# A graph transformer layer on eight cores: bv by a broadcast load, and new engine orders in start-up and attention

## The edit

Four things. bv is loaded as a broadcast to all partitions by the queue of the large loads; its row, the row of ones, the product and the copy are gone. ScalarE rounds Wq's chunk 0 after the first affine map and chunks 1 and 2 after the third. VectorE makes the statistics of tiles 2 and 3 before the second raw copy. The other orders of TensorE, VectorE, ScalarE and GpSimd are moved about by one to a few places.

```diff
 PE_ORDER = ...
-    ... ("U", 0, 5), ("U", 0, 8), ("U", 0, 11), ("S", 0, 1),
+    ... ("U", 0, 5), ("U", 0, 8), ("S", 0, 1), ("U", 0, 11),
-    ... ("U", 1, 5), ("S", 1, 1), ("P", 1, 0), ("R", 0, 2),
+    ... ("U", 1, 5), ("S", 1, 1), ("R", 0, 2), ("P", 1, 0),
-    ... ("R", 1, 1), ("C", 0, "C21"), ("R", 1, 2), ("M", 1, 1), ("R", 1, 3),
+    ... ("R", 1, 1), ("C", 0, "C21"), ("M", 1, 1), ("R", 1, 2), ("R", 1, 3),
@@ loads
             sp.dma_start(w_raw[2][:, :, :], wqkvo[2]).then_inc(w_loaded[2], 16)
+            sp.dma_start(bv_all[:, :], rows_dram[0].partition_broadcast(P)).then_inc(bv_loaded, 16)
             sp.dma_start(bo_all[:, :], rows_dram[1].partition_broadcast(P)).then_inc(bo_loaded, 16)
@@ ScalarE
-            act.dma_start(bv_row, rows_dram[0:1, :]).then_inc(bv_row_loaded, 16)
-            def take_bv():
-                act.wait_ge(bv_spread, 1)
-                act.activation(bv_all[:, :], lin[KC - 1], ACT.Copy).then_inc(bv_ready, 1)
             first_hi(0, 0)
+            wq_hi_of(0)
             first_hi(0, 1)
             first_hi(0, 2)
+            wq_hi_of(1)
+            wq_hi_of(2)
             first_hi(0, 3)
-            wq_hi_of(0)
-            take_bv()
-            wq_hi_of(1)
             first_raw(0, 2)
             first_raw(0, 3)
-            wq_hi_of(2)
             wq_hi_of(3)
...
@@ VectorE
-            dve.memset(ones_row, 1.0).then_inc(ones_filled, 1)
             nx_raw(0, 0)
             first_lo(0, 0)
-            nx_raw(0, 1)
-            first_lo(0, 1)
             wq_lo_of(0)
             ln_stats(2)
             ln_stats(3)
             ln_aggr(2)
             ln_aggr(3)
+            nx_raw(0, 1)
             ln_eps(2, 4)
-            wq_lo_of(2)
+            first_lo(0, 1)
+            first_lo(0, 2)
             ln_norm(2)
             ln_norm(3)
-            first_lo(0, 2)
-            first_lo(0, 3)
+            wq_lo_of(2)
             wq_lo_of(3)
             nx_raw(1, 0)
+            nx_raw(1, 1)
+            first_lo(0, 3)
             first_lo(1, 0)
-            nx_raw(1, 1)
...
-            dve.wait_ge(bv_ready, 1)
+            dve.wait_ge(bv_loaded, 16)
+            mask_and_shift(0, 0)
             take_v(0, 0)
-            mask_and_shift(0, 0)
...
@@ TensorE
-                            if c == 0 and m == KC - 1:
-                                pe.wait_ge(bv_ready, 1)
...
             token_transposes(0, range(2))
-            pe.wait_ge(ones_filled, 1)
-            pe.wait_ge(bv_row_loaded, 16)
-            pe.matmul(lin[KC - 1], ones_row, bv_row, start=True, stop=True).then_inc(bv_spread, 1)
             first_queries(0, range(FIRST_CHUNKS))
```

More of the change, by code:

```diff
@@ L162, in adj_layer @@
             mask = sb("mask", [P, NT, NODES], U8)
-            bv_row, ones_row = probT[0:1, 0].rearrange("p h n -> p (h n)"), expd[0:1, 0].rearrange("p t n -> p (t n)")
             nxT_hi, nxT_raw, nxT_lo = [nx_hi0, nx_hi1], [nx_raw0, nx_raw1], [nx_lo0, nx_lo1]
@@ L233, in adj_layer @@
         w_split = [None] + [sem(f"w{c}_split") for c in "kvo"]
-        mask_loaded, cols_loaded, bv_row_loaded, bo_loaded, b2_loaded = (
-            sem(f"{n}_loaded") for n in ("mask", "cols", "bv_row", "bo", "b2"))
-        ones_filled, bv_spread, bv_ready = sem("ones_filled"), sem("bv_spread"), sem("bv_ready")
+        mask_loaded, cols_loaded, bv_loaded, bo_loaded, b2_loaded = (
+            sem(f"{n}_loaded") for n in ("mask", "cols", "bv", "bo", "b2"))
         filled, ident_done = sem("filled"), sem("ident_done")
@@ L424, in _ @@
             weight_lo(1, slice(0, KC // 2))
-            fill_neg(0)
             rstd_of(0, TILES, NT, TILES)
             weight_lo(3, slice(0, KC))
+            fill_neg(0)
             bias_x(0)
+            fill_neg(1)
+            fill_neg(2)
             bias_x(1)
@@ L431, in _ @@
             bias_x(3)
-            fill_neg(1)
             w2_lo_of(0)
             bias_x(4)
-            fill_neg(2)
             bias_x(5)
@@ L441, in _ @@
             w1_lo_a(0)
-            w2_lo_of(1)
             rstd_of(1, 2, 3, 3)
+            rstd_of(1, 3, 4, 4)
             fill_neg(3)
-            rstd_of(1, 3, 4, 4)
             w1_sums(1)
             rstd_of(1, 4, 5, 5)
+            w2_lo_of(1)
+            w1_lo_s(1)
+            w1_lo_a(1)
+            rstd_of(1, 5, 6, 6)
             bias_x1(4)
-            w1_lo_a(1)
-            w1_lo_s(1)
-            rstd_of(1, 5, 6, 6)
+            t1_sum(4)
+            bias_x1(5)
             rstd_of(1, 6, 7, 7)
             t3_sum(4)
-            t1_sum(4)
-            t1_sum(5)
             rstd_of(1, 7, 8, 8)
             t3_sum(5)
+            t1_sum(5)
+            t3_sum(6)
             t1_sum(6)
-            bias_x1(5)
-            t3_sum(6)
             t1_sum(7)
@@ L628, in _ @@
             first_hi(1, 1)
+            first_raw(1, 2)
             first_hi(1, 2)
             first_hi(1, 3)
-            first_raw(1, 2)
             first_raw(1, 3)
@@ L634, in _ @@
             take_q(0, 0)
+            weight_hi(2)
             take_q(0, 1)
-            weight_hi(2)
             take_q(0, 2)
+            affine(0, nxT_hi, nx_hi_done)
             weight_hi(3)
-            affine(0, nxT_hi, nx_hi_done)
+            take_q(0, 3)
             affine(0, nxT_raw, nx_done)
-            take_k(0, 0)
             affine(1, nxT_hi, nx_hi_done)
@@ L644, in _ @@
             affine(2, nxT_hi, nx_hi_done)
-            take_q(0, 3)
+            take_k(0, 0)
             take_k(0, 1)
+            take_k(0, 2)
             affine(2, nxT_raw, nx_done)
+            take_k(0, 3)
             affine(3, nxT_hi, nx_hi_done)
             affine(3, nxT_raw, nx_done)
-            take_k(0, 2)
-            take_k(0, 3)
             exponent(0, 0)
@@ L659, in _ @@
             att_hi(0, 0)
+            take_k(1, 1)
             take_probT(0, 1)
-            take_k(1, 1)
             att_hi(0, 1)
+            take_q(1, 2)
+            w1_hi_a(0)
+            take_k(1, 2)
+            ln2_affine(0)
             w2_hi_of(1)
-            ln2_affine(0)
+            ln2_affine(1)
+            take_k(1, 3)
+            take_q(1, 3)
             ln2_hi(0)
[L666 to L670, removed]
             ln2_hi(1)
-            take_q(1, 3)
             exponent(1, 0)
@@ L675, in _ @@
             ln2_affine(2)
+            w1_hi_a(1)
             att_hi(1, 0)
             exponent(1, 1)
-            w1_hi_a(1)
-            ln2_hi(2)
             ln2_affine(3)
             w1_hi_s(1)
+            ln2_hi(2)
             ln2_hi(3)
@@ L685, in _ @@
             ln2_affine(4)
+            gelu(0, "C11")
+            h_hi_of(0, "C11")
+            ln2_affine(5)
             ln2_hi(4)
-            gelu(0, "C11")
-            ln2_affine(5)
-            h_hi_of(0, "C11")
             gelu(0, "C21")
@@ L694, in _ @@
             ln2_hi(5)
+            ln2_hi(6)
             snap(1, 0)
-            ln2_hi(6)
+            t_hi_of(0)
             ln2_hi(7)
-            t_hi_of(0)
             t_hi_of(1)
@@ L712, in _ @@
             gelu(1, "C22")
+            gelu(1, "C21")
             h_hi_of(1, "C22")
-            gelu(1, "C21")
             gelu(1, "C12")
@@ L944, in _ @@
             ln_stats(5)
+            ln_stats(6)
             ln_aggr(4)
             ln_aggr(5)
-            ln_stats(6)
+            ln_aggr(6)
+            ln_stats(7)
+            ln_aggr(7)
             weight_lo(1, slice(KC // 2, KC))
-            ln_stats(7)
-            ln_aggr(6)
-            ln_aggr(7)
             ln_eps(TILES, NT)
@@ L961, in _ @@
             nx_lo(3)
-            dve.wait_ge(bv_ready, 1)
+            dve.wait_ge(bv_loaded, 16)
+            mask_and_shift(0, 0)
             take_v(0, 0)
-            mask_and_shift(0, 0)
             take_v(0, 1)
+            take_v(0, 2)
             normalise(0, 0)
-            take_v(0, 2)
             take_v(0, 3)
@@ L983, in _ @@
             mask_and_shift(1, 0)
+            ln2_norm(2)
             residual(0, 3)
-            ln2_norm(2)
             normalise(1, 0)
@@ L989, in _ @@
             take_v(1, 1)
+            ln2_norm(3)
             mask_and_shift(1, 1)
-            ln2_norm(3)
             take_v(1, 2)
@@ L994, in _ @@
             normalise(1, 1)
+            take_v(1, 3)
+            residual(1, 0)
+            ln2_var(4)
             ln2_lo(2)
-            residual(1, 0)
-            take_v(1, 3)
             ln2_lo(3)
-            ln2_var(4)
             ln2_norm(4)
@@ L1004, in _ @@
             residual(1, 2)
+            ln2_norm(5)
             ln2_var(6)
-            ln2_norm(5)
             residual(1, 3)
@@ L1015, in _ @@
             ln2_lo(6)
+            add(1, "C11")
             ln2_lo(7)
-            add(1, "C11")
             t2_sum()
```

## The computation

```python
def _L0_gnn_ref(x, adj_mask, ...):         # x (128, 64, 512) f32, 8 heads of 64, D_FF = 2048
    nx = _layernorm(x, ln1_g, ln1_b)
    q, k, v = nx @ Wq + bq, nx @ Wk + bk, nx @ Wv + bv      # per head
    scores = jnp.einsum('bqhd,bkhd->bhqk', q, k) / np.sqrt(HEAD_DIM)
    scores = jnp.where(adj_mask[:, None, :, :], scores, NEG)
    attn = jax.nn.softmax(scores, axis=-1)
    out = jnp.einsum('bhqk,bkhd->bqhd', attn, v).reshape(B, S, H)
    x = x + out @ Wo + bo
    nx = _layernorm(x, ln2_g, ln2_b)
    return x + jax.nn.gelu(nx @ W1 + b1, approximate=False) @ W2 + b2
```

## Baseline

| | |
|---|---|
| time, median of 3 runs | 294.7 us (294.69 to 295.14) |
| profiled execution, its own time | 295.08 us |
| its span on the slowest core | 293.5 us (cores: 292.3 to 293.5) |
| TensorE busy | 281.0 us (96%) |
| VectorE / ScalarE / GpSimd busy | 160.8 / 145.0 / 132.4 us |
| TensorE, 0 to 12.1 us | 4.14 us busy |
| TensorE, 12.1 to 28 us | 15.85 of 15.9 us |
| TensorE, 28 to 46 us; VectorE there | 18.00 and 16.56 of 18 us |
| TensorE, 80 to 120 us | 39.52 of 40 us |
| granted clock in all of these | 1.00 |

### Its profile

The page is one execution under the profiler, slowest core; times in us unless marked ns, Lnnn a source line. Parts: engine busy times, 40 slices in busy tenths (PEclk is TensorE's granted clock), DMA queues, the critical chain, the costliest instruction groups (busy, mean ns, idle before and its releaser), DMA issues.

```text
span 293.5 us, 5225 instructions; the slowest of 8 cores (292.3 to 293.5 us)
## 1 busy us (share of the span) xinstructions
PE 281.0 (96%) x1774; PEld 232.1 (79%) x1774; DVE 160.8 (55%) x228; ACT 145.0 (49%) x224; POOL 132.4 (45%) x103
## 2 busy tenths in 40 slices
PE   0999999999999999999999999999999999999995
PEld 0599888888888788878888888888888888888884
DVE  2678998763517997576936244243252342432453
ACT  2655941544660396566855354364454354542400
POOL 1215691085160322667396732934754556353000
PEclk9999999999999999999999999999999999999999
DMA  6996000400004000000114004005013031020034
GB/s 175 312 270 223 1 2 0 145 2 0 2 4 107 0 2 2 1 2 1 35 39 128 15 2 143 1 0 145 0 31 113 2 95 49 2 73 0 0 109 180
DMA packets 5932, 17.73 MB, mean 60 GB/s; under 512 B 785, under 2 KB 1169, under 8 KB 5394
## 3 DMA queue, kind: packets, MB, share of 16 engines
q1 hardware_dynamic: 5760, 17.37, 19.5%
q10 hardware_dynamic: 146, 0.02, 0.1%
HBM read 15.29 MB, written 2.10 MB: 59 GB/s over the span
## 4 chain that ended last, share of the span: by engine, by line
PE 91%; DVE 5%; DMA 1%; issue 1%; ACT 0%; DVEq 0%; ACTq 0%
PE lin L89 8%; PE lin L91 7%; PE lin L90 7%; PE ps_out L89 5%; PE ps_r L89 5%; PE ps_r L91 5%; PE ps_out L90 5%; PE ps_r L90 5%; PE ps_out L91 5%; PE ps_x L89 5%; PE ps_x L91 5%; PE ps_x L90 5%; PE ps_z L91 3%; PE ps_z L90 3%; PE ps_z L89 3%; PE lin L1106 2%
## 5 line engine op out<-in xcount | busy, mean ns | idle before, releaser
L883 DVE TENSOR_TENSOR x<-ps_r,x 128x512 f32<-128x512 f32 x30 | 20.7, 691 | 56.6 <-PE ps_r L91 56.6
L590 ACT ACTIVATE snaps<-ps_x 128x512 f32<-128x512 f32 x21 | 12.6, 599 | 37.4 <-PE ps_x L91 37.4
L873 DVE TENSOR_TENSOR h_lo<-h_lo_raw,h_hi 128x512 fp32r<-128x512 f32 x32 | 22.9, 721 | 11.0 <-ACT h_hi L612 11.0
L407 POOL TENSOR_TENSOR w_lo<-w_lo_raw,w_hi 128x1024 fp32r<-128x1024 f32 x7 | 16.8, 2400 | 26.6 <-ACT w_hi L561 26.6
L412 POOL TENSOR_TENSOR w_lo<-w_lo_raw,w_hi 128x1024 fp32r<-128x1024 f32 x8 | 19.2, 2396 | 15.6 <-ACT w_hi L565 15.6
L605 ACT ACTIVATE h_lo_raw<-h_lo_raw,cols 128x512 f32<-128x512 f32 x21 | 15.2, 724 | 22.2 <-DVE h_lo_raw L868 22.2
L89 PE MATMUL ps_out<-w_hi,h_lo 128*128 128x512 f32 x64 | 25.0, 390 | 0.1
L90 PE MATMUL ps_out<-w_lo,h_hi 128*128 128x512 f32 x64 | 24.9, 389 | 0.0
L91 PE MATMUL ps_out<-w_hi,h_hi 128*128 128x512 f32 x64 | 24.9, 389 | 0.0
L334 POOL TENSOR_TENSOR rstd<-var_eps,minus_half 128x1 f32<-128x1 f32 (+2 forms) x12 | 8.9, 740 | 33.1 <-DVE var_eps L842 26.4
L89 PE MATMUL ps_r<-w_hi,h_lo 128*128 128x512 f32 x60 | 23.5, 391 | 0.0
(11 more groups left out here) (189 smaller groups left out, 774.2 us busy)
## 6 DMA issues: line engine op xcount, KB each, us to landing
w_lo_raw<-in_w SPq DMA_DIRECT2D x16, 512.0 KB, 5.4
x<-in_x SPq DMA_DIRECT2D x8, 256.0 KB, 10.2
out<-x SPq DMA_DIRECT2D x7, 256.0 KB, 2.0
wq_lo_raw<-in_wqkvo SPq DMA_DIRECT2D x1, 1024.0 KB, 8.7
wk_lo_raw<-in_wqkvo SPq DMA_DIRECT2D x1, 1024.0 KB, 11.8
wv_lo_raw<-in_wqkvo SPq DMA_DIRECT2D x1, 1024.0 KB, 14.8
wo_lo_raw<-in_wqkvo SPq DMA_DIRECT2D x1, 1024.0 KB, 18.6
bo_all<-in_rows SPq DMA_DIRECT2D x1, 256.0 KB, 16.8
```

The costliest lines, as they stand in the source:

```text
L407: pool.tensor_tensor(w1_lo[n % 2][:, 4:8], w1_raw[n % 2][:, 4:8], w1_hi[n % 2][:, 4:8].bitcast(F32), ALU.subtract).then_inc(w1s_split, 1)
L590: act.activation(snaps[:, j], ps_x[:, :], ACT.Copy).then_inc(snap_done[j], 1)
L873: dve.tensor_tensor(lo, raw, hi.bitcast(F32), ALU.subtract).then_inc(h_split[c], 1)
L883: dve.tensor_tensor(x[:, tile], acc_bank(n, tile), x[:, tile], ALU.add).then_inc(acc_added, 1)
```

## Measured

Change in run time: -0.39%.

| | before | after |
|---|---|---|
| time, median of 14 runs | 295.19 us | 294.07 us |
| ratio, with its 95% interval | | 0.9961 (0.9953 to 0.9969) |
| profiled execution, its own time | 295.08 us | 294.32 us |
| span of the slowest core | 293.5 us | 292.7 us |
| mean of the 8 spans | 293.0 us | 292.0 us |

The kernel is faster by 0.39%, some 1.1 us.

The account below looks back on a forecast made before the run. TensorE was taken to bound the kernel, busy 281.0 of 293.5 us. Start-up and middle gains gave 294.7 - 0.6 - 0.4 = 293.7 us, 8 times in 10 between 292.6 and 295.0.

Parts of the forecast that it names:

- TensorE bounds the kernel: Whole kernel: TensorE is busy 281.0 of 293.5 us, so time can be won only in start-up and few waits.
- The start-up gains 0.6 us: Start-up: Wq's earlier first product, worth 0.75 us, less 0.15 us for Wq's late low part, gives 0.6 us.
- The first product of Wq was to start at 10.8 us: Start-up: with rounding after one map, Wq's first product starts at about 10.8 us, 1.3 us earlier.
- The forecast's own product: Start-up: work done 1.3 us earlier at the slow pace is worth 1.3 x 0.48 / 0.85 = 0.75 us.
- the 0.15 us that it took off: Start-up: the low part of Wq's first chunk on VectorE comes some 0.3 us late, worth 0.15 us.
- The strongest rival: Start-up and attention: a 0.7 us hole delays the fast pace, costing 1.3 us, plus 0.5 us waits; 295.5 us; slower 0.11.
- The order swaps in the middle: Middle: TensorE's waits of 0.5 us for probabilities and 0.2 us for a normalised tile shrink, gaining 0.4 us.
- The broadcast of bv costs nothing: Load queue: bv's broadcast stands behind Wv's load and is needed some 10 us later, so it costs nothing.

Follow-up runs that it names:

- start-up part: Kernel before plus broadcast load of bv, ScalarE's new orders up to Wk's rounding and VectorE's up to tile 4's statistics; 294.63 us, ratio 0.9993.
- later orders alone: Kernel before with start-up and bv's product as before and every later order new; 295.13 us against 295.01 us, ratio 1.0001.

## Review

### Why the prediction was right in its sum and wrong in two of its steps

The forecast was 293.7 us from 294.7 us, 1.0 us less. Measured were 1.1 us less, 294.07 us against 295.19 us, inside the range. That the sum came out so close is partly luck: of its two terms the one in the middle was earned by something that the forecast did not name, and a third gain was not in it. The main cause: the start-up part, with the instructions for bv gone, carries the gain. With it alone on the kernel before, and bv's load moved behind Wo's, the ratio to before was 0.9958 (0.9944 to 0.9971), as good as the whole change's 0.9961. In its profiled execution about two thirds of what it wins ahead of TensorE's last product stand in the start-up (the first product of Wk, which makes the first keys, starts 0.64 us earlier) and one third in a pause of VectorE that moved to where it does no harm (0.34 us). The second part needs no new order: with bv's load alone changed, the same stretch was as short (46.44 instead of 46.77 us from the first to the third transposes of probabilities). With the later orders alone the ratio was 1.0001 (0.9991 to 1.0011).

- TensorE bounds the kernel, and time can be won only in the start-up and in the few waits. Right: from the first product of Wk to TensorE's last product the kernel took 262.61 us before and 262.34 us after, and what differs there are waits of 0.2 to 0.5 us.
- The start-up gains 0.6 us. It gained 0.53 us on the mean of the cores (the first product of Wk started at 26.18 instead of 26.71 us), but not by the terms named. The first product of Wq was to start at 10.8 us, 1.3 us earlier. It started at 11.45 us on the mean, between 10.7 and 12.4 us, 0.4 us earlier: behind the order of ScalarE lay the load of Wq, which landed at 10.83 us on the slowest core and kept ScalarE idle for 1.56 us. Before, the rounding began at 11.38 us right behind four maps, and that showed only that Wq was there by then, not when it had come. With 0.48 / 0.85 as the worth of slow time (the time of four matmuls of 256 columns at the fast and at the slow pace), 0.4 us are worth 0.23 us by estimate. The other part came from the slow pace, which in the profiled executions ended 0.56 us earlier (16.25 instead of 16.81 us), worth 0.56 x (1 - 0.48 / 0.85) = 0.24 us. The two make 0.47 of the 0.53 us. The ends of the slow pace lie between 14.1 and 18.5 us over the cores of all eight kernels, so this half is partly the luck of one execution. The forecast's own product, 1.3 x 0.48 / 0.85, is 0.73 us and not 0.75, and the 0.15 us that it took off for a low part of Wq that VectorE makes late did not arise: on all 8 cores the only wait of TensorE from 9 to 40 us was that for the rounding of Wq's first chunk, 0.7 to 2.9 us.
- The strongest rival was that the hole of 0.7 us left by the product of bv delays the fast pace by 3 us, which with new waits of 0.5 us in attention would end at 295.5 us. The hole did not delay it. With bv's load alone changed, TensorE stood still for 2.05 to 2.31 us on every core and the slow pace ended at 16.79 us on the mean, against 16.81 us. The Trainium skill, "TensorE: Matmul & The Clock Gate", Part 1, says that the matrix array starts at 1.2 GHz and is let up to 2.4 GHz by activity, at a moment that varies from run to run. The 0.85 and 0.48 us for four matmuls of 256 columns, a factor of 1.8, and the scatter of the moment agree; what activity sets the moment no run here shows.
- The order swaps in the middle gain 0.4 us. This step failed. Three swaps of TensorE's order alone gave a ratio of 1.0002 (0.9993 to 1.0010): the wait of 0.5 us for the probabilities turned into one of 0.4 us for ScalarE's map of a tile. The stretch from the first product of Wk to TensorE's end did get 0.27 us shorter in the whole change, but by something else. Before, VectorE stood for 0.41 us between a satisfied wait and the residual addition of tile 2 (the third of the first group), with no cause in the trace, and that addition heads the chain to the probabilities of the second group. The pause sits at a fixed number of VectorE's instruction stream, and the change took out one instruction ahead of it, the fill of the row of ones. With one instruction put back into the changed kernel the pause returned to its old place, that stretch grew from 262.34 to 262.71 us, and the ratio to before went from 0.9961 to 0.9978 (294.07 and 294.50 us). So the orders themselves cost about 0.1 us there (262.71 against 262.61 us before) and the moved pause gave 0.37 us. Without the pause it is the same: the start-up part with bv's load behind Wo's, all later orders old, took 262.29 us where the whole change took 262.34 us. The later orders of the whole change win 0.40 us behind the fourth transposes of probabilities and lose as much ahead of them; what wins there was not taken apart.
- The broadcast of bv costs nothing, since it is needed 10 us later. This step failed as well, though the sum does not show it. What it delays is not bv's reader but the load behind it: on the mean of the cores Wo landed 17.5 us after its issue before, 19.1 us with bv's load ahead of it and 18.2 us with bv's load behind it (single cores scatter, from 15.8 to 19.6 us before). With the later orders of before, Wo's landing came too late for ScalarE on some cores: it stood up to 2.37 us at Wo's rounding, the stretch of TensorE behind the first product of Wk grew by up to 1.7 us, and the time with the start-up part alone was 0.9993 (0.9976 to 1.0010) of before. In the whole change ScalarE makes an affine map before it turns to Wo and takes the queries' last block right behind it, and TensorE does not wait there; with bv's load behind Wo's instead, nobody waits with the old order either. That ScalarE's order is what hides it in the whole change was read from the two traces, not tried by itself, and neither was the whole change with bv's load behind Wo's.
- 0.25 us of the mean span lie behind TensorE's last product (3.70 and 3.45 us). It was not in the sum. The four kernels without the fill of the row of ones took 3.38 to 3.47 us there, the four with it or with the instruction put back 3.56 to 3.70 us, although the moved pause of VectorE, between the last two additions, now stands in this stretch. So the pause shows no cost there. Single cores lie between 3.2 and 4.1 us, and with the instruction put back into the changed kernel only 0.11 of the 0.25 us were lost; what sets the rest was not tried.

### What to carry to other kernels

A broadcast load that nobody needs soon can still make the load behind it land later, as Wo's did here; look at what stands behind the reader of the next load in its engine's order. Where the time is that of the slowest of 8 cores, a stall that strikes one core of eight eats the gain of the other seven, so compare cores and not only means. And when an instruction is taken out of a long unrolled program, look for "issue" pieces of 0.4 us in the chain of waits before and after: the gain or loss may be theirs and not the new order's.

### What the runs showed of the hardware

VectorE stood for about 0.35 us at fixed numbers of its instruction stream, waits counted. In the kernel before, the same pair of waits in the repeated feed-forward step started 69 ns apart at numbers 379, 411, 475 and 507, and 421 ns apart at number 443, on all 8 cores. Number 187, the residual addition of tile 2 in the programs that have the fill or the instruction put back, started 403 to 418 ns behind the end of its wait, on all 8 cores of all four such kernels; in the four kernels without the fill the same addition is number 186 and started 44 or 45 ns behind it; number 571 had a pause of 0.40 us where the instruction was gone, between the last addition's waits. 187, 443 and 571 are multiples of 128 apart. At 59 and 315, the other numbers of that row, VectorE was busy or waiting as well, and no pause can be told from that. In the whole change VectorE's pause at 187 falls behind the residual's start, and that is where the 0.37 us came from. In the trace of the kernel before, core 2, the numbers 187, 315, 443 and 571 start at 89.6, 136.8, 215.8 and 289.9 us, and one of the two instruction queues moved packets of 8192 bytes at 91.2, 137.2, 216.5 and 290.4 us, 0.4 to 1.6 us behind each, and at other times too. That fits a fetch of instructions, but it was not tried. The Trainium skill, "Runtime: NRT & Kernel Launch", section "Instruction fetch mechanics", says that engines stream their instructions by DMA in blocks of 256, and that the cost of crossing a block is mostly hidden; here the pauses at 443 and 571 are 128 apart, and the cost was visible: 0.37 us at number 187.

With bv's load ahead of Wo's and the old later orders, 3 of 12 executions of the start-up part took 295.9 to 296.5 us, and one with bv's load alone changed took 297.4 us. In each of them one core had a mean granted clock of 0.992 or 0.993 and a span of 294.3 to 295.7 us, where its neighbours had 0.998 or more. None of the 5 executions with bv's load behind Wo's, and none of the 50 of the kernel before beside the experiments, had such a core. No trace of such an execution was taken: that TensorE's wait for the late block of queries has to do with it is only argued.
